# Stacked queries in a half-major layout, first projections block by block, expert loads behind later masks

**Profiler page.** How to read it: one execution, slowest core, us unless ns; L and a number is a source line. 1 busy time by engine, 2 the same in 40 slices (tenths; PEclk the granted TensorE clock), 3 DMA queues, 4 the chain that set the end, 5 groups by cost and what they waited for, 6 DMA issues and landing times.

```text
span 1166.8 us, 18366 instructions
## 1 busy us (share of the span) xinstructions
PE 1092.5 (94%) x6080; PEld 523.0 (45%) x6080; DVE 888.6 (76%) x1103; ACT 714.9 (61%) x844; POOL 166.5 (14%) x156
## 2 busy tenths in 40 slices
PE   5499989999999999999989998999999999999976
PEld 4237433743335543333744743374333564333442
DVE  3166688769888689889676768886988867988956
ACT  4354468437885477888427447843788646788821
POOL 2250120202001012001004103020200101200000
PEclk9599999999999999999999999999999999999988
DMA  3991640164001442000164164016300143200000
GB/s 122 190 173 53 129 110 1 37 145 109 1 1 38 105 114 37 2 1 2 37 146 112 41 141 109 1 38 145 99 11 1 38 97 86 37 1 1 1 2 36
DMA packets 65677, 74.36 MB, mean 64 GB/s; under 512 B 14224, under 2 KB 48016, under 8 KB 65552
## 3 DMA queue, kind: packets, MB, share of 16 engines
q1 hardware_dynamic: 49968, 58.74, 19.9%
q0 software_dynamic: 13584, 11.54, 6.6%
q10 hardware_dynamic: 2000, 2.51, 0.7%
HBM read 25.58 MB, written 8.39 MB: 29 GB/s over the span
## 4 chain that ended last, share of the span: by engine, by line
PE 74%; DVE 14%; issue 4%; POOL 3%; SPq 2%; ACT 2%; DMA 1%; ACTq 0%; DVEq 0%; POOLq 0%
PE sc L1074 18%; PE bank L1096 17%; PE sc L964 10%; PE sc L1214 9%; DVE psum_k L763 8%; PE bank L964 7%; PE sc L1114 3%; PE sc L1229 2%; DVE stats L839 2%; SPq L372 2%; DVE res L836 2%; PE bank L1114 2%; POOL prob L471 2%; PE sc L1162 1%; PE bank L1222 1%
## 5 line engine op out<-in xcount | busy, mean ns | idle before, releaser
L594 ACT ACTIVATE prob<-sc 128x1024 f32<-128x1024 f32 x544 | 524.9, 1026 | 173.7 <-PE sc L1074 159.6
L763 DVE TENSOR_TENSOR psum_k<-psum_k,prob 128x2048 f32<-128x2048 f32 x170 | 395.6, 2327 | 5.1
L1074 PE MATMUL sc<-q_st,k_st 128*128 128x512 f32 x1088 | 332.6, 427 | 33.0 <-DMA q_st<-q_lo 13.0
L1074 PEld LDWEIGHTS sc<-q_st,k_st 128*128 128x128 f32 x1088 | 186.2, 191 | 280.5 <-ACT prob L594 177.4
L1096 PE MATMUL bank<-prob,v_sb 128*32 128x512 f32 x2176 | 289.0, 607 | 0.1
L471 POOL TENSOR_SCALAR_AFFINE_SELECT prob<-prob 128x1024 f32<-128x1024 f32 x64 | 88.2, 1414 | 577.2 <-ACT prob L594 577.2
L1214 PE MATMUL sc<-prob,w_sb 128*128 128x512 bf16 x512 | 120.2, 381 | 0.0
L763 DVE TENSOR_TENSOR psum_k<-prob 128x2048 f32<-128x2048 f32 x28 | 64.1, 2290 | 52.6 <-ACT prob L594 44.0
L1096 PEld LDWEIGHTS bank<-prob,v_sb 128*32 128x32 f32 x2176 | 44.0, 108 | 105.6 <-issue 89.2
L624 ACT ACTIVATE prob<-sc 128x512 f32<-128x512 f32 x64 | 38.0, 594 | 75.4 <-PE sc L1214 75.4
L964 PE MATMUL bank<-q_st,wq_hi 128*128 128x512 f32 x240 | 81.1, 403 | 0.0
(11 more groups left out here) (138 smaller groups left out, 994.9 us busy)
## 6 DMA issues: line engine op xcount, KB each, us to landing
q_st<-q_hi SPq DMA_DIRECT2D x128, 128.0 KB, 2.7
q_st<-q_lo SPq DMA_DIRECT2D x128, 128.0 KB, 2.7
res<-in_x SPq DMA_DIRECT2D x8, 1024.0 KB, 5.1
res<-ob_sb POOLq DMA_DIRECT2D x8, 1024.0 KB, 8.1
out_x<-res SPq DMA_DIRECT2D x32, 256.0 KB, 2.6
res<-in_xT SPq DMA_DIRECT2D x7, 1024.0 KB, 5.2
w_sb<-in_w POOLq DMA_DIRECT2D x8, 256.0 KB, 11.3
prob<-in_wqkvT ACTq DMA_DIRECT2D x4, 288.0 KB, 6.0
```

The costliest lines, as they stand in the source:

```text
L594: nc.scalar.activation(prob[t % NP][:, half * HW:(half + 1) * HW], score_half(q // TB, 2 * t + half).rearrange("p m n -> p (m n)"), ACT.Ex ...
L763: nc.vector.tensor_tensor(acc[:, :], first[:, :], prob[t % NP][:, :], ALU.add).then_inc(add_v, 1)
L1074: last = nc.tensor.matmul(dst, k_st[:, k * P:(k + 1) * P], q_st[slot][:, c * HJ:(c + 1) * HJ, at:at + P], start=True, stop=not shift)
```

**Timings so far.**

- median of 3 runs: 1172.41 us (1169.16 to 1172.85)
- the profiled execution: 1168.54 us, span 1166.8 us
- TensorE matmul busy: 1092.5 us (94%)
- VectorE, ScalarE, GpSimd busy: 888.6, 714.9, 166.5 us
- DMA packets: 65677, 74.36 MB; 48016 under 2 KB
- stacking, median from issue to landing: 2.7 us
- loads of w1, w3 (each of 256 KB), the same: 11.3 us

**Computes.**

```python
def attn(x):
    qkv = einsum('bsd,ed->bse', x, Wqkv_w) + Wqkv_b     # 512 q, 32 k, 32 v
    scores = einsum('bqhd,bkd->bhqk', q, k) * 32 ** -0.5
    attn = softmax(where(causal, scores, min))
    ctx = einsum('bhqk,bkd->bqhd', attn, v)
    return einsum('bsd,ed->bse', ctx, out_w) + out_b

def ffn(x):                                             # E = 8, FF = 128, top 2
    top, selected = top_k(x @ router_w.T, 2)
    gates = softmax(top)
    # per chosen expert, in bfloat16: (silu(x @ w1) * (x @ w3)) @ w2, times its gate, summed

x = layernorm(x + attn(x))
x = layernorm(x + ffn(x))
```

**Modification.** q_hi and q_lo get the half of the block as their outer free dimension, so that what one stacking transfer reads of a partition is one run of 4 KB instead of four of 1 KB. All who write or read them are adapted; they also hold the high and low parts of the context. The first block's projections run chunk by chunk for keys, values and query block 0 only; query blocks 1 to 3 follow one after the other, with the high and low splits and the squares queued behind each. The expert loads move from behind masks 0, 1 and 2 to behind masks 2, 3 and 3.

```diff
--- before.py
+++ after.py
@@ -138,8 +138,8 @@
         pick = sb("pick", [P, E], BF16)
         ident_b = sb("ident_b", [P, P], BF16)
 
-        q_hi = sb("q_hi", [P, HJ, BT], F32R)
-        q_lo = sb("q_lo", [P, HJ, BT], F32R)
+        q_hi = sb("q_hi", [P, 2, HJ, PAIR], F32R)
+        q_lo = sb("q_lo", [P, 2, HJ, PAIR], F32R)
         k_st = sb("k_st", [P, S], F32R)
         v_sb = sb("v_sb", [P, NQ, HD])
 
@@ -200,6 +200,9 @@
         ow_raw = psum_k[0][:, :].rearrange("p (c e) -> p c e", c=DC)
 
         ctx_hi, ctx_lo = q_hi, q_lo
+
+        def half_of(t):
+            return slice((t % 2) * P, (t % 2 + 1) * P)
 
 
         sc = ctx.enter_context(nc.psum_tensor("sc", [P, 3, 2, 512], F32))
@@ -371,7 +374,7 @@
                             src = (q_hi, q_hi, q_lo, q_lo)[part]
                             sp.dma_start(
                                 q_st[half][part * HD:(part + 1) * HD, c * HJ:(c + 1) * HJ, :].bitcast(F32),
-                                src[c * HD:(c + 1) * HD, :, half * PAIR:(half + 1) * PAIR].bitcast(F32),
+                                src[c * HD:(c + 1) * HD, half, :, :].bitcast(F32),
                             ).then_inc(stack_in[half][c], 16)
 
             stack_queries(0, 0)
@@ -505,8 +508,11 @@
                             make_rstd(2 * g)
                         if q == TB * g + 1:
                             add_bias(g)
-                        if q < 3:
-                            load_experts(q)
+                        if q == 2:
+                            load_experts(0)
+                        if q == 3:
+                            load_experts(1)
+                            load_experts(2)
                     with if_more(pool, b, g):
 
                         pool.wait_ge(xT_high, count(b, xT_high, g + 1))
@@ -553,21 +559,23 @@
 
             def split_high_q(b, g, j):
                 act.wait_ge(projected, count(b, projected, 5 * g + 2 + j))
-                nc.scalar.activation(q_hi[:, j, :], q_bank(g, j), ACT.Identity,
+                nc.scalar.activation(q_hi[:, :, j, :], q_bank(g, j).rearrange("p (n t) -> p n t", n=2), ACT.Identity,
                                      bias=bq_sb[:, j:j + 1]).then_inc(high_out, 1)
 
             def square_q(b, g, j):
 
                 act.wait_ge(high_out, count(b, high_out, 5 * g + 2 + j))
-                ins = nc.scalar.activation(squares[:, j, :], q_hi[:, j, :].bitcast(F32), ACT.Square)
+                ins = nc.scalar.activation(squares[:, j, :].rearrange("p (n t) -> p n t", n=2),
+                                           q_hi[:, :, j, :].bitcast(F32), ACT.Square)
                 if j == HJ - 1:
                     ins.then_inc(squared, 1)
 
             split_high_k(0, 0)
-            for j in range(HJ):
+            split_high_q(0, 0, 0)
+            square_kv(0, 0)
+            square_q(0, 0, 0)
+            for j in range(1, HJ):
                 split_high_q(0, 0, j)
-            square_kv(0, 0)
-            for j in range(HJ):
                 square_q(0, 0, j)
             act.wait_ge(weights_in, 3 * 16)
             nc.scalar.activation(ow_hi[:, :, :], ow_raw, ACT.Copy).then_inc(ow_high, 1)
@@ -603,7 +611,7 @@
                             act.wait_ge(arrived, count(b, arrived, 64 * (g + 1)))
                     act.wait_ge(ctx_out, count(b, ctx_out, TB * g + t + 1))
                     toks = slice(t * P, (t + 1) * P)
-                    nc.scalar.activation(ctx_hi[:, :, toks], ctxn[:, :, toks], ACT.Copy).then_inc(ctx_high, 1)
+                    nc.scalar.activation(ctx_hi[:, t // 2, :, half_of(t)], ctxn[:, :, toks], ACT.Copy).then_inc(ctx_high, 1)
 
                 def split_high_x(g):
 
@@ -679,8 +687,8 @@
             def split_low_q(b, g, j):
                 dve.wait_ge(high_out, count(b, high_out, 5 * g + 2 + j))
                 nc.vector.scalar_tensor_tensor(
-                    out=q_lo[:, j, :], in0=q_bank(g, j), scalar=bq_sb[:, j:j + 1],
-                    in1=q_hi[:, j, :].bitcast(F32), op0=ALU.add, op1=ALU.subtract).then_inc(low_out, 1)
+                    out=q_lo[:, :, j, :], in0=q_bank(g, j).rearrange("p (n t) -> p n t", n=2),
+                    scalar=bq_sb[:, j:j + 1], in1=q_hi[:, :, j, :].bitcast(F32), op0=ALU.add, op1=ALU.subtract).then_inc(low_out, 1)
 
             def keep_v(b, g):
                 dve.wait_ge(vT_turned, count(b, vT_turned, g + 1))
@@ -726,9 +734,11 @@
                                         ALU.mult).then_inc(verdict_ready, 1)
 
             split_low_k(0, 0)
+            split_low_q(0, 0, 0)
+            split_low_q(0, 0, 1)
             keep_v(0, 0)
-            for j in range(HJ):
-                split_low_q(0, 0, j)
+            split_low_q(0, 0, 2)
+            split_low_q(0, 0, 3)
             fold_norms(0, 0)
             top_of_norms(0, 0)
             judge(0, 0)
@@ -828,8 +838,8 @@
 
                     dve.wait_ge(ctx_high, count(b, ctx_high, TB * g + t + 1))
                     toks = slice(t * P, (t + 1) * P)
-                    nc.vector.tensor_tensor(ctx_lo[:, :, toks], ctxn[:, :, toks],
-                                            ctx_hi[:, :, toks].bitcast(F32), ALU.subtract).then_inc(ctx_low, 1)
+                    nc.vector.tensor_tensor(ctx_lo[:, t // 2, :, half_of(t)], ctxn[:, :, toks],
+                                            ctx_hi[:, t // 2, :, half_of(t)].bitcast(F32), ALU.subtract).then_inc(ctx_low, 1)
 
                 def residual(g, t, src, done):
                     r = res[g % 2][:, t, :]
@@ -1015,14 +1025,17 @@
 
             for c in range(DC):
                 pe.wait_ge(first_low, 2 * (c + 1))
-                for n in range(1 + HJ):
-                    bank, cols = ((LOW[4][0:2 * HD, :], slice(D, D + 2 * HD)) if n == 0
-                                  else (q_bank(0, n - 1), slice((n - 1) * P, n * P)))
+                for bank, cols in ((LOW[4][0:2 * HD, :], slice(D, D + 2 * HD)), (q_bank(0, 0), slice(0, P))):
                     last = product(bank, (wq_hi, wq_lo), (xT_hi, xT_lo), c, cols)
                     if c == DC - 1:
                         last.then_inc(projected, 1)
-            pe.wait_ge(consts_ready, 1)
-            turn_v(0, 0)
+            for j in range(1, HJ):
+                for c in range(DC):
+                    last = product(q_bank(0, j), (wq_hi, wq_lo), (xT_hi, xT_lo), c, slice(j * P, (j + 1) * P))
+                last.then_inc(projected, 1)
+                if j == 1:
+                    pe.wait_ge(consts_ready, 1)
+                    turn_v(0, 0)
             pe.wait_ge(v_ready, 1)
             sum_squares(0, 0)
             turn_norms(0, 0)
@@ -1152,7 +1165,7 @@
                         pe.wait_ge(rden_ready, count(b, rden_ready, TB * g + TB - 1))
                     pe.wait_ge(ctx_low, count(b, ctx_low, TB * g + t + 1))
                     for c in range(DC):
-                        last = product(LOW[t], (ctx_hi, ctx_lo), (ow_hi, ow_lo), c, slice(t * P, (t + 1) * P))
+                        last = product(LOW[t], (ctx_hi[:, t // 2], ctx_lo[:, t // 2]), (ow_hi, ow_lo), c, half_of(t))
                     last.then_inc(outproj, 1)
 
                 def turn_x1(g):
```

**Effect.** The edit hardly moved the run time (-0.47%).

The changed kernel takes 1164.20 us (median of 20 executions, 1159.88 to 1169.36); the one before, timed beside it, 1170.48 us (20 executions, 1165.77 to 1174.84). The ratio is 0.9953, with a 95% interval of 0.9939 to 0.9966, so the change takes 4.0 to 7.1 us off. Single executions of either kernel spread over 9 us.

The account below looks back on a forecast made before the run. It took the opening's wait for stacked queries, on saturated DMA engines, as the bound. Gains of 6.5 to 12 us and 2 to 3 us summed to 8.5 to 15, taken as 12: 1160.5 us, range 1153.5 to 1167.

Parts of the forecast that it names:

- The sum up to the first output projection: Opening: 6.5 to 12 us from earlier second-pair scores plus 2 to 3 from the mask, 8.5 to 15 us, 12 taken.
- the step that carried it unchanged to the end: After the opening: later chain work is untouched by the layout, so the shift carries to the end; later stages give nothing.
- Splits behind each block start the stacking some 2.5 us sooner: First projections: the chain's 2.64 us for four low splits becomes about 1.4, and stacking starts some 2.5 us sooner.
- The last transfer lands in 2.7 us and not in 6.8, and the second pair's scores come 6.5 to 12 us sooner: Stacking: 4 KB runs and departed expert loads save about 4 us on the last transfer; scores, then at 57.84 us, come sooner.
- The mask no longer held by loads gives back 2 to 3 us: GpSimd's mask, held by a 1.48 us expert load, leaves VectorE idle 4.54 us; moving loads returns 2 to 3 us.
- The bias add's wait for x: GpSimd's bias add waited 10.99 us for x; x still lands after the stacking, so part of the wait stays.
- The strongest way to the slower side, long pieces that spread worse over the queues: Stacking: 32 long pieces each take 1 us longer than their issue slot, backlog eats the gain, about 1182 us; slower given 0.03.

**Why the prediction was right in its side, and twice too large.**

The forecast was 1160.5 us, about 12 us faster, within 1153.5 to 1167. The measured 1164.2 us, 5.5 us faster by the ratio of 0.9953 (0.9939 to 0.9966), lies inside. Part of that is luck: the gains had been added up to 8.5 to 15 us, and 5.5 is below them; the stated range was wider, and the forecast was counted from a median of three runs, 1172.41 us, that stood 1.9 us above the 1170.48 measured beside the change. The sum up to the first output projection held; the step that carried it unchanged to the end failed.

The main cause of the outcome (TensorE's scores and value products of a block and the first part of its output projection stand in a branch, the second part behind it): moving the expert loads out of the stacking's way frees the opening, but TensorE, now early, leaves its branch while the same loads still fill the DMA engines. The 16 KB of instructions behind the branch are fetched through these engines and start 2.5 to 3.0 us late, so TensorE stalls for 2.66 us and goes on at a slow clock. In the profiles the whole change is 10.82 us ahead at the first output projection (70.90 us against 81.72) and 6.75 us at its second part (80.00 against 86.75), a stretch that takes 9.10 us instead of 5.03. With the two late groups of loads moved behind that point and nothing else altered, the stretch takes 4.85 us and the kernel 1159.39 us (ratio 0.9913, 0.9886 to 0.9941), 10.2 us by that ratio and near the 12 that had been forecast for the change itself.

Point by point:

- **Splits behind each block start the stacking some 2.5 us sooner.** The two traces say 2.5 (28.30 to 25.77 us), but 1 us of it was this profile of the kernel before: measured from the first matmul, of the eight kernels profiled the three with the old order of projections take 19.46 to 20.52 us and the five with the new one 17.49 to 18.86, on average 1.6 us less. Right in mechanism, over-sized by about 1 us.
- **The last transfer lands in 2.7 us and not in 6.8, and the second pair's scores come 6.5 to 12 us sooner.** It landed in 2.43 us, and the scores came at 48.67 us instead of 57.84, 9.2 us sooner. Right. But the prediction gave the credit to the 4 KB runs as much as to the moved loads. With the layout alone the stretch from the first transfer to those scores is 29.53 us against 29.54; with the loads moved alone it is 24.11; with both 22.90 to 23.75. So the layout brings nothing by itself and up to 1.2 us once the loads are gone. Four times fewer packets left SyncE's queue at 19.4% of DMA time, where it had been 19.9%. The Trainium skill, "DMA: Bandwidth & Descriptors", section "Why small descriptors are slow (HBM only)", says that transfers between SBUF and SBUF don't suffer the penalty of small descriptors; these are such transfers, and the traces agree.
- **The mask no longer held by loads gives back 2 to 3 us.** The stretch from the second pair's scores to the output projection went from 23.88 to 22.23 us, and to 22.01 to 22.61 in the other kernels with moved loads. Right in mechanism, a little less than forecast. The bias add's wait for x was expected to stay in part: it stayed (10.04 us idle for GpSimd), but off the chain.
- **"All later chain work is matmuls, adds and masks that the new layout leaves alone", so the shift carries to the end.** This step failed, and it cost 4.1 us. It looked at what the later work is and not at what the moved loads would meet there. GpSimd now issues the first group of loads at 56.21 us instead of 44.84, the second at 62.97 instead of 62.59 and the last at 66.46 instead of 68.17; their last packets end at 80.0 us, where they ended at 82.4. But TensorE comes to the end of its branch at 73.89 us and not at 84.71, and meets them there: a DMA share of 1.78 from 70 to 74 us, where it had met 0.05. The lead itself brought about the collision: TensorE is 10.8 us early, the loads are 2.4. Of the eight kernels profiled (the two, and six that undo or alter one part), the stall came in both that have the loads behind masks 2, 3 and 3 and the branch, the changed kernel and the old one with the loads alone moved (9.10 and 9.22 us for the stretch), and in none of the other six (4.84 to 5.03). Taking the branch out of TensorE's code while the loads stay gives 4.85 us at a DMA share of 1.82, and 1158.89 us for the kernel (ratio 0.9908, 0.9876 to 0.9939; its other seven branches are gone too, so this is not the price of the one gap alone). What is left is the fetch of the code behind the branch. In the traces a 16 KB packet of TensorE's instruction queue starts 3.0 and 2.9 us after the branch's last 12 matmuls began in the two kernels that stall, and 0.1 to 0.5 us after in the five others with the branch; these matmuls take 3.0 us and hide the early ones. Without the branch there is no such packet. The Trainium skill, "Runtime: NRT & Kernel Launch", section "Instruction fetch mechanics", states such a rule: a taken branch to code outside the window that is loaded forces a DMA fetch before execution goes on. By that rule the stall needs a branch, and the traces agree: 2.66 us and a packet with it, neither without.
- **Some of the 4.1 us is clock.** The idle 2.66 us is followed by matmuls at a granted clock of 0.50, the 1.2 GHz level: 16 of them in 3.45 us and not 1.85 to 1.92, so 1.5 us of the 4.1.
- **The strongest way to the slower side, long pieces that spread worse over the queues**, did not show: the median from issue to landing fell from 2.7 to 2.4 us. No row gave its 1 us more for each transfer, and its time of 1182 us does not follow from its terms: 32 transfers 1 us late each, against 12 us gained, would be some 1192.

The parts don't add up from timings alone. Loads alone gave a ratio of 0.9989 (0.9972 to 1.0007), layout and projections together 0.9997 (0.9981 to 1.0013), all three 0.9953. The intervals are 3 to 4 us wide. In the traces, from the first matmul to the first output projection, they nearly do: loads alone 8.2 us sooner, layout and projections together 3.1, all three 10.8. That the fetch waits behind the expert loads rests on when it starts with and without them; the traces do not show it waiting in a queue.

**What to carry to other kernels.**

When background transfers are moved out of one critical wait, follow them to where they run now and list everything there that needs the DMA engines, the instructions behind a branch included. A lead has to be read at several places of the two traces, not only where it arises: here 10.8 us became 6.8 within 10 us. And before pieces are made longer, see what else is in the queue: the same stacking was 5.4 us faster with the loads gone, and not at all with 4 KB runs alone.

**What the hardware showed that was not expected.**

An idle of under 3 us that no semaphore explains, in a branch that always goes the same way, was worth 4 us. It also shows where no data moves: at the end of the last block's branch the kernel with the loads moved alone has, in the chain and in the stage around it,

```profile
1103.38 2.99 PE sc L967 x12
1106.37 2.12 issue
1108.49 2.82 PE bank L1117 x24
```

```profile
1100.00:1160.00 60.00, 45.84 (x236) 24.65 (x237) 38.42 (x85) 14.73 (x24) 2.53 (x4) 0.95 0.01 2
```

2.12 us of it, at a DMA share of 0.01 over this stretch. The kernel before idles 0.48 us at that place, the changed one 0.61. The instruction queue tells them apart. During the 12 matmuls ahead of the gap, from 1103.38 to 1106.37 us here and from 1106.03 to 1109.00 us in the kernel before, two packets start here and one there. The line for the two:

```profile
q8 instruction: 2, 0.03, 7.5%
```

In the seven kernels with the branch the fourth and the eighth block make 14 such places. At all of them the first packet starts some 0.8 to 1.0 us after the 12 matmuls began, and not with them; at eight it is one packet, and TensorE idles 0.44 to 0.85 us, at six there are two, and it idles 2.05 to 2.40. In the kernel without the branch TensorE has no unexplained idle time ahead of the last denominators of any block. So busy queues are not the only thing that makes leaving a branch slow: the idle time goes with how late the fetch starts within the branch's last matmuls, and with the number of its packets. Why two packets come at some of these places, and in other traces of the same place one, was not settled.
